# The front of a fused eight-core attention and feed-forward kernel: order of loads, selections and transposes

## What was changed

Loads: batches 2 and 3 are now loaded by separate transfers with separate semaphores, batch 2 ahead of the rotation table and batch 3 behind it; the selection matrices, before in one transfer with the rotation table, come last of the five. VectorE's `rotate` waits for the rotation table alone. First group: keys are selected, reduced, stacked and padded ahead of the queries (`rank` gives the count that each step waits for). The fill ahead of the selections is four small products on zeros in place of seven on `a_select`. ScalarE copies batch 2's turned rows between the two `pad` steps. Batch 3 is turned after the first unit of maxima and its fill, and the ten filling products in front of it become six.

```diff
         first_in = sem("first_in")
         tables_in = sem("tables_in")
+        rotation_in = sem("rotation_in")
         wide_in = sem("wide_in")
         later_in = sem("later_in")
         ffn_w_in = sem("ffn_w_in")
         b_w_in = sem("b_w_in")
-        arrived = [sem(f"xa_in{k}") for k in range(NG + 1)]
-        xa_in = [arrived[k] for k in (0, 1, 2, 2, 3, 3, 4, 4)]
+        arrived = [sem(f"xa_in{k}") for k in range(NG + 2)]
+        xa_in = [arrived[k] for k in (0, 1, 2, 3, 4, 4, 5, 5)]
         x_in = sem("x_in")
         pool_set = sem("pool_set")
...
         }
         TURN = -3
+        SECOND_TURNED = -20
         FILL_UNTIL = -3
         FILLERS = 2
...
             return next((u for u, step in STEPS[stage].items() if step == k), None)
+        def rank(u, qk):
+
+            return 2 * u + (1 - qk if u == 0 else qk) + 1
+
         def less_set(u, qk):
...
                                      RDC[r][row:row + 1, :].unsqueeze(1).broadcast_to([1, DB, P])).then_inc(rd_copied[r], 16)
-            split = columns(FIRST, "sel_q").start
+            selections, rotation = columns(FIRST, "sel_q").start, columns(FIRST, "rot").start
             load_batches(0, 1)
             load_batches(1, 1)
-            sp.dma_start(C1[:, 0:split], d["first"][:, 0:split]).then_inc(first_in, 16)
-            sp.dma_start(C1[:, split:], d["first"][:, split:]).then_inc(tables_in, 16)
-            load_batches(2, 2)
+            sp.dma_start(C1[:, 0:selections], d["first"][:, 0:selections]).then_inc(first_in, 16)
+            load_batches(2, 1)
+            sp.dma_start(C1[:, rotation:], d["first"][:, rotation:]).then_inc(rotation_in, 16)
+            load_batches(3, 1)
+            sp.dma_start(C1[:, selections:rotation], d["first"][:, selections:rotation]).then_inc(tables_in, 16)
             load_batches(4, 2)
             sp.dma_start(CW[:], d["wide"].partition_broadcast(P)).then_inc(wide_in, 16)
...
                     pe.wait_ge(xt_copied, bl + 1 if u == 1 else u * BPG + 1)
                 elif u > 1:
-                    pe.wait_ge(stacked, 2 * u if u == 3 else 1)
+                    pe.wait_ge(stacked, 2 * u if u == 3 else 2)
                 for t in range(TT):
                     last = nc.tensor.transpose(pT[u][bl][:, t * P:(t + 1) * P], XN[SET[u]][:, bl, t, :], IDENT)
...
                 wait(pe, max_reduced, n - 2)
                 pe.wait_ge(padded, HALF * g + a + 1)
+                if n == 0:
+                    pe.wait_ge(stacked, rank(0, 0))
                 tokens, rows = slice(qt * P, (qt + 1) * P), slice(h * 2 * 32, (h + 1) * 2 * 32)
                 nc.tensor.matmul(pM[n % 3][:], QS[g][rows, tokens], KP[g][a][rows], start=True, stop=True).then_inc(max_filled, 1)
...
             warm_up(3)
             project(0)
-            keep_busy(7, pM[2])
+            warm_up(4)
+            select_first(1)
             select_first(0)
-            select_first(1)
             turn_x(1, 0)
-            keep_busy(10, pM[2])
-            turn_x(1, 1)
+            keep_busy(6, pM[2])
             for k in range(-AHEAD, LAST_STEP):
                 if k + AHEAD < UNITS:
...
                 if 0 <= k < UNITS and k % 2 == 0:
                     score_unit(k // 2)
+                if k == SECOND_TURNED:
+                    turn_x(1, 1)
                 if (u := unit_at(k, "turn_x0")) is not None:
                     turn_x(u, 0)
...
             def less(u, qk):
-                act.wait_ge(sel_done, 2 * u + qk + 1)
+                act.wait_ge(sel_done, rank(u, qk))
                 if u > 0:
                     act.wait_ge(stacked, 2 * u + qk)
...
             def pad(g, a):
-                act.wait_ge(stacked, 2 * g + 2)
+                act.wait_ge(stacked, rank(g, 1))
                 nc.scalar.activation(KP[g][a], KS[g].bitcast(F32), ACT.Identity, scale=first("half")[:, a:a + 1], bias=0.0)\
                     .then_inc(padded, 1)
...
             start = columns(FIRST, "sel_q").start
             nc.scalar.activation(SEL[:], C1[:, start:start + 2 * P], ACT.Copy).then_inc(sel_copied, 1)
+            less(0, 1)
             less(0, 0)
-            less(0, 1)
+            pad(0, 0)
             copy_xt(1, 0)
-            for a in range(HALF):
-                pad(0, a)
+            pad(0, 1)
             copy_xt(1, 1)
             load_table(ACT.Exp)
...
             def stack(u, qk):
-                dve.wait_ge(less_done, 2 * u + qk + 1)
+                dve.wait_ge(less_done, rank(u, qk))
                 nc.vector.tensor_tensor((QS, KS)[qk][u][:], pSel[u][qk][:], LESS[less_set(u, qk)], ALU.add).then_inc(stacked, 1)
...
             for t in range(TT - 1):
                 tile_statistics(3, t)
-            dve.wait_ge(tables_in, 16)
+            dve.wait_ge(rotation_in, 16)
             rotate(0)
             tile_statistics(3, TT - 1)
...
             for t in range(TT // 2):
                 tile_statistics(4, t)
+            stack(0, 1)
             stack(0, 0)
-            stack(0, 1)
             for t in range(TT // 2, TT):
                 tile_statistics(4, t)
```

## The program it belongs to

```python
def attn_a(x):            # 16 heads of 8; attention over the tokens of a batch
    q, k, v = split(x @ qkv_w.T + qkv_b)
    q = q * cos + rotate_half(q) * sin          # rotation table: 8 rows by 512 tokens
    k = k * cos + rotate_half(k) * sin
    p = softmax(einsum('abhqd,abhkd->abhqk', q, k) * 8 ** -0.5)
    o = einsum('abhqk,bhkd->abhqd', p, v)       # a is 1, b the batch, h the head
    # heads ahead of batches, then read as (8, 512, 128): heads 2c and 2c + 1 make batch c
    return swapaxes(o, 1, 2).reshape(8, 512, 128) @ proj_w.T + proj_b

x = x + attn_a(layernorm(x))
x = x + ffn(layernorm(x))      # layernorm, 128 -> 512 silu, 512 -> 128, dequantized weights
x = x + attn_b(layernorm(x))   # 16 heads of 64, causal
x = x + ffn(layernorm(x))
```

## Baseline

| | |
|---|---|
| time, median of 2 runs | 216.46 us |
| time of the profiled execution | 216.25 us |
| its span, slowest of 8 cores (core 1) | 214.2 us |
| spans of the 8 cores | 212.5 to 214.2 us |
| granted TensorE clock, every core | 0.998 to 1.000 of full speed |
| busy: TensorE / VectorE / ScalarE / GpSimd | 197.7 / 136.2 / 124.1 / 103.2 us |
| chain that ended last, share by engine | TensorE 63%, VectorE 14%, ScalarE 7%, GpSimd 5%, DMA 4% |
| load of batches 2 and 3, issue and landing | 2.65 us, 11.15 us |
| first reduction of the 64 units starts | 19.08 us |

### Profiler output for the unedited kernel

How to read it: one execution, slowest core, us unless ns; L and a number is a source line. 1 busy time by engine, 2 the same in 40 slices (tenths; PEclk the granted TensorE clock), 3 DMA queues, 4 the chain that set the end, 5 groups by cost and what they waited for, 6 DMA issues and landing times.

```text
span 214.2 us, 4733 instructions; the slowest of 8 cores (212.5 to 214.2 us)
## 1 busy us (share of the span) xinstructions
PE 197.7 (92%) x1790; PEld 129.2 (60%) x1790; DVE 136.2 (64%) x297; ACT 124.1 (58%) x217; POOL 103.2 (48%) x149
## 2 busy tenths in 40 slices
PE   6869989999998999988989989999999999999993
PEld 6736543443453453537966757576858677667993
DVE  3588999967969565406539555476565756446651
ACT  2218969886875668691765645463647373381080
POOL 6345580997990004902520091827465463860370
PEclk9999999999999999999999999999999999999999
DMA  5999500000001000000000000333351616240001
GB/s 136 284 244 301 217 2 0 5 0 0 0 3 37 3 0 3 0 5 5 0 0 0 3 0 3 22 27 27 25 44 10 43 13 42 14 39 3 2 5 49
DMA packets 8934, 8.65 MB, mean 40 GB/s; under 512 B 1104, under 2 KB 7248, under 8 KB 8784
## 3 DMA queue, kind: packets, MB, share of 16 engines
q1 hardware_dynamic: 8912, 8.35, 21.4%
HBM read 6.31 MB, written 0.26 MB: 31 GB/s over the span
## 4 chain that ended last, share of the span: by engine, by line
PE 63%; DVE 14%; ACT 7%; POOL 5%; issue 5%; DMA 4%; SPq 1%; ACTq 0%; DVEq 0%; POOLq 0%
PE bank L1004 9%; PE bank L1016 7%; PE bank L809 6%; PE bank L747 5%; DVE a_neg_max L1474 4%; DMA x_all<-in_x_all 4%; PE bank L799 4%; PE bank L958 4%; PE bank L1044 3%; PE bank L888 3%; PE bank L932 2%; ACT a_probs L1251 2%; PE bank L933 2%; PE bank L980 2%; PE bank L935 2%
## 5 line engine op out<-in xcount | busy, mean ns | idle before, releaser
L1474 DVE TENSOR_REDUCE a_neg_max<-bank 128x1 f32<-128x512 f32 x64 | 40.6, 681 | 8.1 <-PE bank L747 8.0
L1251 ACT ACTIVATE a_probs<-bank 128x1024 f32<-128x1024 f32 x32 | 32.5, 1026 | 12.9 <-PE bank L799 12.6
L1318 ACT ACTIVATE a_probs<-bank 128x1024 f32<-128x1024 f32 (+1 forms) x24 | 22.9, 956 | 25.1 <-PE bank L1004 25.0
L606 POOL TENSOR_SCALAR_AFFINE_SELECT a_probs<-a_probs 128x256 f32<-128x256 f32 (+1 forms) x24 | 11.9, 513 | 39.9 <-ACT a_probs L1318 39.9
L1592 DVE TENSOR_REDUCE a_neg_max<-bank 128x2 f32<-128x768 f32 (+1 forms) x16 | 17.5, 1091 | 11.1 <-PE bank L970 11.1
L577 POOL TENSOR_TENSOR f_rstd<-f_var,minus_half 128x2 f32<-128x2 f32 x8 | 5.5, 703 | 36.7 <-DVE f_var L1518 36.7
L1016 PE MATMUL bank<-a_probs,x_all 128*64 128x512 f32 (+3 forms) x128 | 19.2, 440 | 0.0
L809 PE MATMUL bank<-a_probs,a_v_stack 128*32 128x512 f32 x128 | 17.9, 604 | 0.8 <-ACT a_probs L1251 0.8
L622 POOL TENSOR_TENSOR a_probs<-a_probs 128x512 f32<-128x512 f32 (+1 forms) x14 | 15.4, 1098 | 1.6
L1016 PEld LDWEIGHTS bank<-a_probs,x_all 128*64 128x64 f32 x128 | 8.4, 136 | 10.7 <-issue 9.3
L1004 PE MATMUL bank<-b_k,b_k 64*128 64x256 f32 (+2 forms) x88 | 13.8, 319 | 0.0
(11 more groups left out here) (207 smaller groups left out, 499.0 us busy)
## 6 DMA issues: line engine op xcount, KB each, us to landing
x_all<-in_x_all SPq DMA_DIRECT2D x3, 512.0 KB, 9.3
a_probs<-b_recip_den SPq DMA_DIRECT2D x48, 32.0 KB, 3.2
b_raw<-in_wqk_b SPq DMA_DIRECT2D x1, 1024.0 KB, 12.7
wide_consts<-in_wide SPq DMA_DIRECT2D x1, 704.0 KB, 12.5
x_all<-in_x_all SPq DMA_DIRECT2D x2, 256.0 KB, 2.8
fc_q<-in_fc_q SPq DMA_DIRECT2D x2, 256.0 KB, 12.2
b_raw<-in_wv_b SPq DMA_DIRECT2D x1, 512.0 KB, 10.0
b_wo<-in_wo SPq DMA_DIRECT2D x1, 512.0 KB, 10.8
```

The source lines that it names most:

```text
L606: last = nc.gpsimd.affine_select(out=to, in_=to, compare_op=ALU.is_ge, fill=0.0, base=0, pattern=[[0, 4 // len(blocks)], [1, P]], channel_ ...
L1251: nc.scalar.activation(PR[kt][:, a:a + HALF + 1:HALF, :], score_slot(n), ACT.Exp, scale=SCALE_A).then_inc(exp_done, 1)
L1318: nc.scalar.activation(to, src, ACT.Exp, scale=SCALE_B).then_inc(b_exp, 1)
L1474: nc.vector.tensor_reduce(NMW[g % 2][:, qt, 32 * p:32 * p + 1], pM[n % 3][:], AX.X, ALU.max, negate=True)\
```

## On the chip

The edit saved 1.2% of the run time.

| | before | after |
|---|---|---|
| time, median | 216.57 us (215.91 to 218.17, 10 runs) | 214.34 us (213.86 to 214.97, 11 runs) |
| ratio | | 0.9881, 95% interval 0.9855 to 0.9908 |
| spans of the 8 cores, profiled execution | 212.5 to 214.2 us | 211.4 to 213.1 us on seven |

The change makes the kernel 1.2% faster.

The account below looks back on a forecast made before the run. Ahead of the first maxima VectorE's list was taken as the bound. Rotation 1.8 us earlier plus 0.6 us idling, less 0.3 us new waiting, gives 2.1; less 0.3 leaves 1.8 us: 214.7 us, between 213.6 and 216.2 us.

Parts of the forecast that it names:

- VectorE's 2.46 us wait: Ahead of the first maxima: VectorE, done with two batches at 8.71 us, waits for batches 2 and 3, landing at 11.15 us.
- The times of the front: Estimated landings: rotation table 9.5, batch 3 10.6, selections 11.2 us; rotation starts near 11.4, first reduction about 17.0 us.
- 0.3 us for new waiting for batch 3: Before the first reduction: some 0.3 us subtracted from the 1.8 + 0.6 us gain, because VectorE may now await batch 3.
- 0.6 us to the new orders: Between rotation and first reduction: VectorE's 0.59 us idling for the first product goes, query and key steps no longer behind batch 3.
- nearly all of the front's shift is kept to the end: Behind reduction one: VectorE is nearly full, its order unchanged, so nearly all the 2.1 us should be kept up to 40 us.
- The 0.3 us taken off for places that move less: Behind the first reduction: 0.3 us subtracted where GpSimd or ScalarE's late statistics do not move as far.
- The size: Whole kernel: 2.1 - 0.3 = 1.8 us faster, giving 214.7 us; within 2% was given 0.94.
- The way to a slower kernel: Thinner filling idles TensorE awaiting selections; its clock halves, 3.9 us of products between 12 and 18 us double: 218 us.

## Looking back

### Why the prediction was right, and where its steps were off

The forecast was 214.7 us, the changed kernel took 214.34 us.

**The main cause.** The gain comes from the loads: VectorE, whose list bounds the front, no longer stands still until batches 2 and 3 have landed together, behind the tables. With the loads alone the kernel took 215.01 us, with the orders alone 217.98 us, with both 214.94 us, where the kernel before took 217.8 us on the same chip. (On a chip where the kernel before took 215.49 us there was less to win, and both halves counted: 214.59 us with the loads alone, 214.87 us with the orders alone.) In the traces the statistics of batch 2 start at 8.45 to 9.43 us on all cores with the full change, without a wait, and at 9.6 to 11.2 us in the kernel before.

**That VectorE's 2.46 us wait is what the change removes** was right: on core 1 the wait is gone, with 0.43 us of new waiting for batch 3 in its place.

**The times of the front** were close, in part by luck: rotation forecast at 11.4 us, found at 11.79 on core 1 and 11.26 to 11.79 us on the other cores that waited little, but 12.50 and 13.04 us on two where batch 3 landed late; selections forecast at 11.2, ScalarE's wait for them ended at 11.37 us; first reduction forecast at 17.0, found at 16.95 us. On core 1 the very first load landed 0.46 us later than in the trace of before, which the forecast could not know. Two terms of its sum made up for that. It took off 0.3 us for new waiting for batch 3, which cost core 1 nothing: behind the late first load its projection ended only at 11.64 us, and the rotation started 7.8 us after the first statistics, as on the cores that did not wait for batch 3. (On another core, where batch 3 landed at 12.44 us, the wait cost 1.4 us, so one term for all cores was the wrong form.) And it gave 0.6 us to the new orders between the rotation and the first reduction, where every core without another wait gained 0.77 us (5.15 for 5.92 us). Had the first load landed at its old time, up to 0.46 us more could have been gained on this core (an estimate), less what it would then have waited for batch 3.

**That nearly all of the front's shift is kept to the end** was right, and more exactly than was argued: from the second group's rotation to VectorE's last operation every core of all kernels took 190.5 us (start of the one to end of the other), within 0.2 us, bar one at half clock (192.25 us). The front's shift reaches the end whole, behind that point.

**The 0.3 us taken off for places that move less** had the right size and a reason that was only half right. It was put on GpSimd and on ScalarE's late statistics. Nothing was lost behind the second group's rotation, where those statistics are taken in. The loss, 0.34 us on every core without another wait, is all between the first reduction (2.13 us earlier on core 1) and the second group's rotation (1.79). That rotation follows batch 3: normalized by GpSimd, turned, copied, projected. GpSimd ended the normalization 1.35 us earlier (16.55 for 17.90 us), and the late turn with the keys ahead shortened the way from there from 2.98 to 2.54 us: 1.35 + 0.44 = 1.79 us. The first reduction was the wrong mark to count by, since three reductions without batch 3 can run ahead and then wait.

**The size** was forecast 1.8 us under 216.46 us; the medians are 2.23 us apart (216.57 and 214.34 us). The step that was mis-sized is the wait, 2.46 us, taken from one core of a single execution. Batches 2 and 3 land at another time on every core and in every execution, and the slowest core is the one with the last landing: 11.17 us in the trace of before, 12.57 us in that of the orders alone. This fits a kernel before that was unsteady from chip to chip (215.49, 216.57, 217.8 us) beside a full change that was less so (214.34, 214.84, 214.94 us). It was not traced on the chips where it took 215.49 or 217.8 us, so that its own landings made the difference is likely and not shown.

**The way to a slower kernel, a fall of TensorE's clock through thinner filling while the selections are awaited,** named a real effect, but the timed runs show it mostly in the kernel before, and where it was traced it came behind a late batch and not behind the selections. In the kernel before, on the chips where it took 217.8 us, a core had a mean clock of 0.992 or less in 14 of 19 runs; with the loads alone or the full change on those chips no core was under 0.997 in 12 runs. On one of these chips the three runs of the kernel before in which every core kept the full clock took 216.25 to 216.8 us, the nine others 217.39 to 219.07 us, so part of what the loads gain there is this loss that no longer happens. With the orders alone it showed how: batches 2 and 3 landed at 12.57 us, TensorE idled 2.89 us, then ran at half speed until 20 us, which cost 0.83 us at the first reduction and 1.07 us at the second group's rotation. The Trainium skill, "TensorE: Matmul & The Clock Gate", Part 1, says that the array's clock is throttled by default and that activity releases it. This trace agrees in the two levels, 0.50 behind the idle stretch and 1.00 from 20 us on; the clock was still 1.00 through the idle stretch and fell only after the products had begun again at 15.35 us.

Late batches 4 and 5 can do the same to the changed kernel. VectorE comes to their statistics at 14.30 us on core 1, before the change at 15.65 us, so a landing that was early enough before can now be waited for. That happened on 3 of the 64 cores traced with the new loads and on none of 24 with the old. In one profiled execution of the changed kernel the two batches landed at 15.73 us on one core, the selected keys waited behind their statistics, TensorE idled 2.15 us and ran at half clock up to about 27 us; the core's span was 217.1 us, those of the others 211.4 to 213.1 us. Two rows of its timeline:

```profile
15.73 0.49 DVE L1424 BATCH_NORM_STATS2 a_stats<-x_all 128x6 f32<-128x128 f32 x2 [1.69 <-DMA x_all<-in_x_all]
...
17.61 0.79 PE L757 MATMUL bank<-b_k,b_q 64*128 64x512 f32 x1 [2.15 <-ACT b_k L1255]
```

The windows of that core (columns: length, busy us of TensorE, weight loads, VectorE, ScalarE, GpSimd, then granted clock, DMA share, GB/s):

```profile
15.00:17.00 2.00, 0.46 (x4) 0.25 (x3) 1.27 (x4) 0.16 (x1) 1.21 (x3) 1.00 0.96 293
17.00:18.00 1.00, 0.39 (x3) 0.39 (x3) 0.96 (x6) 1.00 (x3) 0.00 (x0) 0.69 0.93 225
18.00:21.00 3.00, 3.00 (x17) 1.95 (x19) 1.85 (x8) 2.17 (x10) 1.04 (x1) 0.50 0.99 308
...
24.00:27.00 3.00, 3.00 (x15) 1.13 (x14) 1.56 (x3) 2.29 (x12) 1.43 (x3) 0.50 0.49 176
27.00:30.00 3.00, 3.00 (x20) 2.26 (x18) 2.43 (x6) 2.80 (x13) 2.90 (x7) 0.90 0.04 16
```

TensorE is nearly idle from 15 to 17 us while the clock is still full, and busy from 18 to 27 us at half of it.

**Left open.** The new orders shorten the front by 0.43 us in the traces, but beside the new loads no timed run shows it: the full change lies 0.07 us under the loads alone. Why the orders alone did not gain those 0.4 us where the kernel before took 217.8 us (217.98 us) is open, since the kernel before was not traced on that chip. A hint is the clock: with the orders alone a core had a mean clock of 0.992 or less in all 10 runs, in the kernel before in 9 of 12 on that chip, too few to tell. The filling was not tried by itself; by the rows the one ahead of the selections is as long as before (1.16 us for 1.09 us), the one behind them shorter (0.96 us for 1.45 us).

### What to carry to other kernels

Where an engine works through a fixed list, load what that list takes next ahead of tables that are needed later; here the new order of the loads alone was worth 0.5% on one chip and 1.0% on another, and the front's shift reached the end undiminished. That each piece of the tables needs a transfer and a semaphore of its own is not shown: with both tables in one transfer the kernel took 214.62 us, cut in two 214.84 us. On several cores the time is that of the last landing: read the wait on all cores, not on one, and put it between the smallest and the largest. A list that starts earlier also comes earlier to its next load, so look at that landing too. Count the shift at a place that all the data of the next stage has passed, such as the second group's rotation here, not at the first operation of a stage.

### What the runs showed of the hardware

The same transfer, in the same place of the queue, landed at times that differed by up to 3.2 us between the cores of one execution: in the kernel with the orders alone, batches 2 and 3 let VectorE go on at 9.36 us on core 0 and at 12.57 us on core 3, though batch 0 had landed on them within 0.2 us (3.55 and 3.75 us). The Trainium skill, "HBM Reference", Specifications (TRN2), says that the two cores of a pair share their memory's bandwidth; whether that is the reason here no run isolates.

The end was not steady either: from VectorE's last operation to the end of the span it took 2.59 to 2.85 us on all cores of the three profiled kernels with the old loads, but 2.2 to 3.3 us in the eight with the new ones, 2.35 us or less on 33 of their 64 cores. The last store itself is the same in all; no cause for this was found.
